# Two of the three PSUM-to-SBUF copies of each map move from ScalarE to VectorE in a five-layer block kernel

## The chip, the cores and the metric

The kernel runs on one core of a Trainium2 chip. The metric is the device time of one execution in microseconds (us). A core has TensorE (PE in the profile; PEld are its weight loads), VectorE (DVE), ScalarE (ACT), GpSimd (POOL) and SyncE (SP). Each engine runs its own list of instructions in order, and they meet only at semaphores. TensorE writes to PSUM; ScalarE and VectorE read PSUM and write to SBUF.

## The reference, cut to what matters

`x` is 128 sequences of 128 output tokens and 64 channels. Five residual layers follow each other: a depthwise convolution with a normalisation, a small Gram-matrix attention, an attention whose keys and values come out of a product-key memory, a second linear attention, and a layer of 8 experts of which 2 are taken. The third one is where the change lies:

```
scores, idx = top_k(sim, 16)                       # of 64 sub-keys, on each of two sides
score = scores[0][..., :, None] + scores[1][..., None, :]
final_scores, pk_idx = top_k(score, 16)            # 16 of the 256 pairs
kv_scores = softmax(final_scores)
k = einsum('bnhk,bnhkd->bnhd', kv_scores, keys_table[ind])     # 8 heads, 4096 rows each
v = einsum('bnhk,bnhkd->bnhd', kv_scores, values_table[ind])
```

So each token needs, for each of 8 heads, a weighted sum of 16 of 4096 table rows.

## The kernel before

Sequences are taken two at a time: 64 pairs, each with 2 x 128 tokens. Three heads of a pair are **gathered**: GpSimd fetches the 16 rows of each token by indirect DMA (tile `gath`), and VectorE multiplies and adds them (L938 to L949). The other five heads are **dense**, numbered 0 to 4: TensorE multiplies all 4096 rows (tile `tab`, streamed from HBM) by a weight matrix that is zero for the rows not taken. A dense head takes 32 chunks of 128 rows, and a chunk is one *beat*: 160 beats for a pair.

The weights of two beats are made in a bank of PSUM, `p_s`, of which there are three: TensorE adds up ranks (L1414), ScalarE turns them into a penalty (L1169), TensorE adds the exponents (L1423), ScalarE writes the exponential to `ew` (L1174), and TensorE multiplies `tab` by it into `p_d` (L1436). ScalarE spends two 128x512 instructions on every two beats.

The input of L1414 and L1423 is the head's **map**, tile `mov`: 1 + 4 blocks of 128x256 fp16. It is made one head ahead, in three fills. TensorE transposes and sums one-hot ranks and score pieces (made by VectorE, tiles `rank_hot` and `pieces`) into the one bank `p_g`, and ScalarE copies the bank to `mov`:

- fill 0: 32 matmuls (L1378), then an ACTIVATE with a bias (L1158), 128x256;
- fill 1: 4 matmuls (L1388), then a plain copy (L1160), 128x512 fp32 to fp16;
- fill 2: 8 matmuls (L1397), then the same copy (L1160).

The bank `p_g` is single. Every fill waits until the copy of the one before has counted up `bank_free`, and a copy waits until the fill has counted up `map_tr`. Between fill 0 and fill 1, `p_g` also carries the finished sum of an earlier head (L1443, emptied by ScalarE in L1188).

The order on each engine is written out by hand. Every stage is a Python generator that yields a due beat before it emits instructions, and `interleave` merges the generators by these numbers. `at_fill` gives the beat of a fill (9.25, 15.25 and 17.25 beats into the head before, later for head 0), and a copy is due 1.15 beats after its fill. Other generators merge into the same three lists: `front` (first two layers of the pair after next), `select` (top-k of the next pair, on VectorE in four rounds L755 to L785 and then L789 to L902), `weigh` (the gathered rows), and `back` (the attention and the last two layers of the pair before). The numbers decide only the order. If an engine runs late, all that stands behind it in its list is late too.

Names that the prediction uses, on VectorE: L755/L780 top-8 search, L785 its indices, L809/L814 search and replacement among the candidate pairs, L859/L865/L869 the choice of the table index, L989 `neg_kmax`, L996 `l_a`, L671 one step of a reciprocal root, L1037 `xn`, L689 `xh`, L966 `row_inv`, L970 `k_t`. On TensorE: L1555 waits for `l_a`, L1566 for `xn`, L1340 for `xh`, L1515 for `prob` of ScalarE (L1242).

Of the kernel before, what the change touches and what calls it, by code (L numbers as in the profile page):

```python
# [14 lines left out]
ACT = mybir.ActivationFunctionType  # L15
# [5 lines left out]
T = T_IN // STRIDE  # L21
# [15 lines left out]
DENSE = 5  # L37
# [81 lines left out]
def at_prep(d, beat):  # L119


    return CHUNKS * ((d - 1) % DENSE) + LAG + beat
# [3 lines left out]
FILLS = ((0, 1), (1, 3), (3, 5))  # L126
# [4 lines left out]
def at_fill(d, part):  # L131
    return at_prep(d, (FILL_AT if d > 0 else FIRST_FILL_AT)[part])
# [16 lines left out]
def mov_slot(d):  # L149

    return 2 if DENSE % 2 and d == DENSE - 1 else d % 2
# [86 lines left out]
def positive(value):  # L238
    return not isinstance(value, int) or value > 0


def build(nc, x, rows, conv_m, attn_w_src, wqpk_t, keys_t, wq, table, wo, wqkv, wout, wr, w1, b1_t, w2, dense_t, out):
    ctx = ExitStack()

    def sb(name, shape, dt=F32):
        return ctx.enter_context(nc.sbuf_tensor(name, shape, dt))

    def sem(name):
        return ctx.enter_context(nc.semaphore(name))

    def psum(name, shape):
        return ctx.enter_context(nc.psum_tensor(name, shape, F32))
# [19 lines left out]
    rank_off = sb("rank_off", [128, 1])  # L272
# [74 lines left out]
    mov = [sb(f"mov{d}", [128, 1 + LAYOUTS, 2 * T], F16) for d in range(MOV_RING)]  # L347
# [62 lines left out]
    p_g = psum("p_g", [128, 512])  # L410
# [40 lines left out]
    bank_free = sem("bank_free")  # L451
    pieces_ready = sem("pieces_ready")
    ranks_ready = sem("ranks_ready")
    map_tr = sem("map_tr")
# [211 lines left out]
    def _(dve):  # L666
        V = nc.vector
# [73 lines left out]
        def select(pair):  # L741
# [158 lines left out]
            for p in range(2):  # L900
                for s in range(SIDES):
                    V.tensor_copy(rank_key[:, DENSE * p:DENSE * p + DENSE, :, s, :],  # L902
                                  top_i[:, s, HEADS * p + GATHERED:HEADS * p + HEADS, :, None]
                                  .to_broadcast([T, DENSE, TOPK, 2]))
            V_sync()
            yield from prepare(pair, 0)

        def prepare(pair, d):
            hots = [rank_hot[p][:, :, :, :].rearrange("t r s (c i) -> t r s c i", i=2) for p in range(2)]
            for p in range(2):  # L910
                yield at_fill(d, 0) + 2 * p - 10.2
                if p == 0 and positive(3 * DENSE * pair.n + 3 * d - 2):
                    dve.wait_ge(map_tr, 3 * DENSE * pair.n + 3 * d - 2)
                shape = [T, TOPK * SIDES, SUBKEYS // 2, 2]
                V.tensor_tensor(hots[p].rearrange("t r s c i -> t (r s) c i"),  # L915
                                iota_k[:, :].rearrange("t (c i) -> t c i", i=2)[:, None, :, :].to_broadcast(shape),
                                rank_key[:, DENSE * p + d, :, :, :].rearrange("t r s i -> t (r s) i")[:, :, None, :]
                                .to_broadcast(shape), ALU.is_equal)
            V_sync()
            for p in range(2):  # L920
                yield at_fill(d, 0) + p - 6.2
                V.tensor_tensor(hots[p][:, :, 0, :, :], hots[p][:, :, 0, :, :],  # L922
                                rank_val[:, DENSE * p + d, :, None, :].to_broadcast([T, TOPK, SUBKEYS // 2, 2]),
                                ALU.mult).then_inc(ranks_ready, 1)

        def prep(pair):
            for d in range(1, DENSE):
                yield from prepare(pair, d)
# [164 lines left out]
    def _(act):  # L1093
        A = nc.scalar
# [10 lines left out]
        for c in range(2):  # L1105
            last = A.copy(score_w[:, 512 * c:512 * c + 512], px[:, c, :])
# [29 lines left out]
        def select(pair):  # L1136
            count = pair.n + 1
            yield EARLY["q_copy"] + 0.8
            act.wait_ge(xh2_tr, count)
            A.copy(xh2_t[pair.par][:, :], p_f[:, 0:128]).then_inc(xh2_t_ready, 1)  # L1140
            for u in range(4):
                yield at_unit(u, 0) - (0.8 if u == 0 else 2.4)
                act.wait_ge(sim_mm, 4 * pair.n + u + 1)
                A.copy(sim[:, u, :, :].rearrange("t h k -> t (h k)"), p_f[:, :]).then_inc(sim_ready, 1)  # L1144
            yield at_select(48.5)
            act.wait_ge(fin_d_ready, count)
            A.activation(fin_e[:, :, :], fin_d[:, :, :], ACT.Exp).then_inc(fin_e_ready, 1)
            yield max(at_select(49.0), BACK["root1"] + 1)
            A.copy(h1[pair.par][:, :, :], h1_new[:, :, :]).then_inc(h1_kept, 1)
            yield from prepare(pair, 0)  # L1150

        def prepare(pair, d):
            for part, (first, last) in enumerate(FILLS):
                yield at_fill(d, part) + (2.15 if part == 0 else 1.15)
                act.wait_ge(map_tr, 3 * DENSE * pair.n + 3 * d + part + 1)
                into = mov[mov_slot(d)][:, first:last, :].rearrange("q a t -> q (a t)")
                if part == 0:
                    A.activation(into, p_g[:, 0:2 * T], ACT.Identity, bias=rank_off[:, 0:1]).then_inc(bank_free, 1)  # L1158
                else:
                    A.copy(into, p_g[:, 0:2 * T * (last - first)]).then_inc(bank_free, 1)  # L1160

        def prep(pair):
            for d in range(1, DENSE):
                yield from prepare(pair, d)
# [487 lines left out]
```

## Time and profile before

| | before |
|---|---|
| median of 3 runs | 11015.43 us (11011.72 to 11017.97) |
| the profiled execution, its own time | 11002.74 us |
| its span, first to last instruction | 11001.0 us |
| TensorE busy | 10047.6 us, 91% |
| VectorE busy | 8710.8 us, 79% |
| ScalarE busy | 7763.9 us, 71% |
| GpSimd busy | 6309.3 us, 57% |
| mean granted TensorE clock | 0.981 |

Busy is the time in which an engine executes something. An engine that is 79% busy over the whole span may be the limit of some stretch of it, so the stretches are read one by one. The profiled execution was 0.1% shorter than the median of the three runs.

### The profile page before, as it was taken

The page shows a single profiled execution, that of the slowest core. Times are in us where ns is not written, and L with a number is a line of the kernel's source. Part 1 is how long each engine was busy: PE and PEld are TensorE (multiplying, and loading weights), DVE is VectorE, ACT ScalarE, POOL GpSimd, SP SyncE. Part 2 cuts the span into 40 slices and gives each one's busy share as a digit, 9 for nine tenths or more (in the row PEclk, how much of TensorE's full clock was granted, in tenths as well). Part 3 has the DMA queues.
Part 4 walks back from the last instruction along what each step waited for, and adds up shares of the span by engine and source line. Part 5 has one row for each costly group of instructions (what it writes and reads, how often), then busy time and mean ns, then how long its engine had stood idle before and what let it go on. Part 6 is the DMA issues. An engine that isn't in the chain of part 4 may idle for free.

```text
span 11001.0 us, 260917 instructions
## 1 busy us (share of the span) xinstructions
PE 10047.6 (91%) x72608; PEld 7627.2 (69%) x72608; DVE 8710.8 (79%) x41793; ACT 7763.9 (71%) x17491; POOL 6309.3 (57%) x6186
## 2 busy tenths in 40 slices
PE   5999989999999999999999999999999999999998
PEld 4766767767677676776776776676767767667666
DVE  7878778788787787887877878878778778787783
ACT  4777767777777777777777777777777777777775
POOL 5655556555555555555555555555555555555553
PEclk9999999999999999999999999999999999999998
DMA  2333333333333333333333333333333333333332
GB/s 77 104 103 102 101 100 104 102 100 105 101 103 102 101 103 102 101 103 102 102 102 101 104 101 99 105 102 102 101 103 103 102 100 104 102 102 101 102 103 71
DMA packets 603741, 1107.29 MB, mean 101 GB/s; under 512 B 158672, under 2 KB 175568, under 8 KB 602192
## 3 DMA queue, kind: packets, MB, share of 16 engines
q1 hardware_dynamic: 405328, 686.35, 20.4%
q0 software_dynamic: 196608, 403.05, 14.0%
q8 instruction: 635, 10.40, 0.4%
q14 instruction: 882, 7.23, 0.2%
q10 hardware_dynamic: 288, 0.27, 0.0%
HBM read 1084.90 MB, written 4.19 MB: 99 GB/s over the span
## 4 chain that ended last, share of the span: by engine, by line
PE 41%; DVE 34%; ACT 11%; issue 7%; DVEq 7%; POOL 0%; ACTq 0%; DMA 0%; POOLq 0%
PE p_d L1436 14%; DVE gath L943 5%; PE p_s L1423 4%; PE p_s L1414 4%; PE p_g L1378 4%; ACT ew L1174 3%; ACT prob L1242 3%; PE p_f L1362 2%; DVE rank_hot L915 2%; PE p_x L1586 2%; PE p_x L1579 2%; DVE cand L814 2%; ACT p_s L1169 1%; DVE idx_f L869 1%; DVE sim L853 1%
## 5 line engine op out<-in xcount | busy, mean ns | idle before, releaser
L654 POOL DMA_INDIRECT gath<-in_table,idx x6144 | 6285.1, 1023 | 4574.1 <-PE p_d L1436 3538.7
L1436 PE MATMUL p_d<-ew,tab 128*128 128x256 f32 x20480 | 6241.5, 387 | 0.9 <-ACT dense_t_sb L1180 0.8
L1174 ACT ACTIVATE ew<-p_s 128x512 f32<-128x512 f32 x5120 | 3089.1, 603 | 1302.8 <-PE p_s L1423 1223.1
L1169 ACT ACTIVATE p_s<-p_s 128x512 f32<-128x512 f32 x5120 | 3060.5, 598 | 1196.5 <-PE p_s L1414 1135.7
L1436 PEld LDWEIGHTS p_d<-ew,tab 128*128 128x128 f32 x20480 | 3146.5, 194 | 157.3 <-issue 22.5
L1423 PE MATMUL p_s<-mov,piece_sel 128*128 128x256 f16 x10240 | 1987.4, 276 | 163.6 <-ACT p_s L1169 163.6
L1414 PE MATMUL p_s<-mov,rank_sel 128*128 128x256 f16 x10240 | 1984.5, 276 | 60.5 <-issue 31.0
L1414 PEld LDWEIGHTS p_s<-mov,rank_sel 128*128 128x128 f16 x10240 | 959.4, 100 | 871.5 <-ACT ew L1174 234.0
L1423 PEld LDWEIGHTS p_s<-mov,piece_sel 128*128 128x128 f16 x10240 | 934.8, 99 | 809.9 <-ACT p_s L1169 250.1
L943 DVE SCALAR_TENSOR_TENSOR gath<-gath,kv_w 128x128 f32<-128x128 f32 x4608 | 1307.8, 345 | 64.2
L915 DVE TENSOR_TENSOR rank_hot<-iota_k,rank_key 128x2048 f16<-128x2048 f16 x640 | 776.8, 1222 | 84.1 <-issue 71.5
L1378 PEld LDWEIGHTS p_g<-ident_rank,rank_hot 128*128 128x128 f16 x10240 | 631.5, 99 | 113.9 <-issue 30.0
L1378 PE MATMUL p_g<-ident_rank,rank_hot 128*128 128x128 f16 x10240 | 688.5, 221 | 4.4 <-DVE rank_hot L922 4.2
L755 DVE MAX8 top<-sim 128x8 f32<-128x64 f32 x2048 | 291.5, 211 | 415.2 <-ACT sim L1144 414.0
L922 DVE TENSOR_TENSOR rank_hot<-rank_hot,rank_val 128x1024 f16<-128x1024 f16 x640 | 424.4, 688 | 29.3 <-issue 0.9
L763 DVE FIND_INDEX8 top_i<-top,sim 128x8 uint32<-128x64 f32 x2048 | 409.8, 219 | 0.0
L785 DVE FIND_INDEX8 top_i<-top,sim 128x8 uint32<-128x64 f32 x2048 | 407.2, 218 | 2.3 <-issue 0.5
L938 DVE TENSOR_SCALAR gath<-gath,kv_w 128x128 f32<-128x128 f32 x1536 | 337.4, 290 | 88.7 <-DMA gath<-in_table,idx 74.0
L771 DVE MATCH_REPLACE8 sim<-top,sim 128x64 f32<-128x64 f32 x2048 | 402.9, 208 | 0.0
L1242 ACT ACTIVATE prob<-p_x,neg_max 128x128 f32<-128x128 f32 x1024 | 375.6, 390 | 11.9 <-DVE neg_max L962 11.9
L1160 ACT CAST mov<-p_g 128x512 f16<-128x512 f32 x640 | 378.4, 591 | 1.1 <-PE p_g L1388 0.6
L671 DVE SCALAR_TENSOR_TENSOR f_tmp<-f_mv,f_rstd 128x2 f32<-128x2 f32 x128 | 20.6, 161 | 365.4 <-ACT f_rstd L1112 356.5
(238 smaller groups left out, 12242.9 us busy)
## 6 DMA issues: line engine op xcount, KB each, us to landing
tab<-in_dense_t SPq DMA_DIRECT2D x2560, 256.0 KB
gath<-in_table,idx POOLq DMA_INDIRECT x6144
xin<-in_x SPq DMA_DIRECT2D x64, 128.0 KB, 2.2
out<-h_out SPq DMA_DIRECT2D x64, 64.0 KB, 1.7
row_consts<-in_rows SPq DMA_DIRECT2D x1, 548.0 KB, 4.2
w_sb<-in_w SPq DMA_DIRECT2D x1, 512.0 KB, 5.9
w_sb<-in_w ACTq DMA_DIRECT2D x1, 256.0 KB, 4.5
gath<-in_wqpk_t SPq DMA_DIRECT2D x1, 256.0 KB, 5.4
```

The source lines that it names most:

```text
L654: G.indirect_dma_start(out=gath[:, slot, k, :], out_offset=None, in_=table[:, :], in_offset=bass.IndirectOffsetOnAxis(ap=idx[pair.par][:, ...
L763: V.max_index(tops_i[:, h, 0:8], tops[:, h, 0:8], sim[:, u, h, :])
L915: V.tensor_tensor(hots[p].rearrange("t r s c i -> t (r s) c i"), iota_k[:, :].rearrange("t (c i) -> t c i", i=2)[:, None, :, :].to_broadca ...
L922: V.tensor_tensor(hots[p][:, :, 0, :, :], hots[p][:, :, 0, :, :], rank_val[:, DENSE * p + d, :, None, :].to_broadcast([T, TOPK, SUBKEYS // ...
L943: V.scalar_tensor_tensor(rows[:, k, :], rows[:, first + k, :], share[:, first + k:first + k + 1], rows[:, k, :], ALU.mult, ALU.add)
L1169: A.activation(bank[:, :], bank[:, :], ACT.Relu, scale=-STEEP).then_inc(penalty_ready, 1)
L1174: A.activation(ew[:, slot:slot + 2, :].rearrange("m c t -> m (c t)"), p_s[u % PS_RING][:, :], ACT.Exp, scale=-1.0).then_inc(weights_ready, 1)
L1242: last = A.activation(prob[:, a, hp, :], px[:, a, T * hp:T * hp + T], ACT.Exp, bias=neg_max[:, h:h + 1], accum_out=row_sum[:, a, hp:hp + 1])
L1378: last = M(p_g[:, T * p:T * p + T], rank_hot[p][:, r, :, :].rearrange("t s i -> t (s i)"), ident_rank[:, r, :], start=(r == 0), stop=(r == ...
L1414: last = M(p_s[u % PS_RING][:, 2 * T * i:2 * T * i + 2 * T], rank_sel[:, k + i, :], mov[mov_slot(d)][:, 0, :], start=(i == 0), stop=False, ...
L1423: last = M(p_s[u % PS_RING][:, 2 * T * i:2 * T * i + 2 * T], piece_sel[:, k + i, :], mov[mov_slot(d)][:, MAP_OF[layout], :], start=False, ...
L1436: M(p_d[:, 0:2 * T], tab[:, u % TAB_RING, i, :], ew[:, c % EW_RING, :], start=(k == 0), stop=(k == CHUNKS - 1)).then_inc(product_done, 1)
```

## The change

VectorE takes over the copies of fill 1 and fill 2 of every dense head; ScalarE keeps the one of fill 0, which has the bias. The due beats are the same. Semaphores and their counts are the same, too: `bank_free` is now counted up by VectorE for two of three fills.

```
@@ vector, prepare(pair, d): behind the two rank_hot products
+            for part in (1, 2):
+                first, last = FILLS[part]
+                yield at_fill(d, part) + 1.15
+                dve.wait_ge(map_tr, 3 * DENSE * pair.n + 3 * d + part + 1)
+                V.tensor_copy(mov[mov_slot(d)][:, first:last, :].rearrange("q a t -> q (a t)"),
+                              p_g[:, 0:2 * T * (last - first)]).then_inc(bank_free, 1)
@@ scalar, prepare(pair, d)
-            for part, (first, last) in enumerate(FILLS):
-                yield at_fill(d, part) + (2.15 if part == 0 else 1.15)
-                act.wait_ge(map_tr, 3 * DENSE * pair.n + 3 * d + part + 1)
-                into = mov[mov_slot(d)][:, first:last, :].rearrange("q a t -> q (a t)")
-                if part == 0:
-                    A.activation(into, p_g[:, 0:2 * T], ACT.Identity, bias=rank_off[:, 0:1]).then_inc(bank_free, 1)
-                else:
-                    A.copy(into, p_g[:, 0:2 * T * (last - first)]).then_inc(bank_free, 1)
+            yield at_fill(d, 0) + 2.15
+            act.wait_ge(map_tr, 3 * DENSE * pair.n + 3 * d + 1)
+            A.activation(mov[mov_slot(d)][:, 0, :], p_g[:, 0:2 * T], ACT.Identity, bias=rank_off[:, 0:1]
+                         ).then_inc(bank_free, 1)
```

In the changed kernel the copy is L929, and line numbers behind it on VectorE are 6 higher. TensorE's, GpSimd's and SyncE's lists keep their order. VectorE's list in the loop over pairs, at the maps of heads 1 and 2, ahead of the change (a round of `select`):

```order
L771 MATCH_REPLACE sim<-top,sim 128x64 x8
L774 SCALAR_TENSOR_TENSOR pieces<-below,pieces 128x10x32
L780 MAX top<-sim 128x8 x8
L785 MAX_INDEX top_i<-top,sim 128x8 x8
L513 REGISTER_ALU
```

The same place with the change (REGISTER_ALU works out the number that the wait asks for):

```order
L774 SCALAR_TENSOR_TENSOR pieces<-below,pieces 128x10x32
L780 MAX top<-sim 128x8 x4
L928 REGISTER_ALU
L929 CAST mov<-p_g 128x512
L780 MAX top<-sim 128x8 x4
L785 MAX_INDEX top_i<-top,sim 128x8 x4
L928 REGISTER_ALU
L929 CAST mov<-p_g 128x512
L785 MAX_INDEX top_i<-top,sim 128x8 x4
```

The first copy stands behind the fourth of eight searches, the second behind the fourth of eight index look-ups. For head 3 the first copy stands just ahead of the first L814, and the second as this piece of VectorE's difference shows, ahead of `neg_kmax`:

```order
-L814 MATCH_REPLACE cand<-fin,cand 128x50 x8
-L989 TENSOR_REDUCE neg_kmax<-p_x 128x1
-L814 MATCH_REPLACE cand<-fin,cand 128x50 x4
-L938 TENSOR_SCALAR gath<-gath,kv_w 128x128 x4
-L943 SCALAR_TENSOR_TENSOR gath<-gath,kv_w 128x128 x4
+L814 MATCH_REPLACE cand<-fin,cand 128x50 x4
+L928 REGISTER_ALU
+L929 CAST mov<-p_g 128x512
+L814 MATCH_REPLACE cand<-fin,cand 128x50 x4
+L995 TENSOR_REDUCE neg_kmax<-p_x 128x1
```

Both copies of head 3 are ahead of everything that leads to `l_a`. VectorE's list at the map of head 4, before the change:

```order
L859 TENSOR_TENSOR sim<-sim,cand_i 128x2496
L938 TENSOR_SCALAR gath<-gath,kv_w 128x128 x4
L1012 REGISTER_ALU
L671 SCALAR_TENSOR_TENSOR b_tmp<-b_mv,b_rstd 128x2
L673 SCALAR_TENSOR_TENSOR b_tmp<-b_tmp,b_rstd 128x2
L675 SCALAR_TENSOR_TENSOR b_rstd<-b_tmp,b_rstd 128x2
L1015 SCALAR_TENSOR_TENSOR xh<-xh,b_rstd,row_consts 128x64 x2
L1017 TENSOR_TENSOR h<-h,xh 128x128
L943 SCALAR_TENSOR_TENSOR gath<-gath,kv_w 128x128 x4
L865 TENSOR_TENSOR sim<-sim 128x48x26
```

And with the change, from behind L859 on:

```order
L928 REGISTER_ALU
L929 CAST mov<-p_g 128x512
L944 TENSOR_SCALAR gath<-gath,kv_w 128x128 x4
L1018 REGISTER_ALU
L671 SCALAR_TENSOR_TENSOR b_tmp<-b_mv,b_rstd 128x2
L673 SCALAR_TENSOR_TENSOR b_tmp<-b_tmp,b_rstd 128x2
L675 SCALAR_TENSOR_TENSOR b_rstd<-b_tmp,b_rstd 128x2
L1021 SCALAR_TENSOR_TENSOR xh<-xh,b_rstd,row_consts 128x64 x2
L1023 TENSOR_TENSOR h<-h,xh 128x128
L949 SCALAR_TENSOR_TENSOR gath<-gath,kv_w 128x128 x4
L928 REGISTER_ALU
L929 CAST mov<-p_g 128x512
```

The first copy comes in ahead of the reciprocal root, the second ahead of L865. For head 0 the first copy stands ahead of L733 and the second behind L683, ahead of an L671.

## Rows read from the trace of the kernel before

**Rows 1.** The page: span, then busy us, share and instructions of each engine.

```profile
span 11001.0 us, 260917 instructions
...
PE 10047.6 (91%) x72608; PEld 7627.2 (69%) x72608; DVE 8710.8 (79%) x41793; ACT 7763.9 (71%) x17491; POOL 6309.3 (57%) x6186
```

**Rows 2.** The page: the chain that ended last, shares of the span by engine.

```profile
PE 41%; DVE 34%; ACT 11%; issue 7%; DVEq 7%; POOL 0%; ACTq 0%; DMA 0%; POOLq 0%
```

**Rows 3.** Groups of VectorE: shapes, count, busy us, mean ns, idle us before.

```profile
L970 DVE TENSOR_TENSOR k_t<-p_x,row_inv 128x512 f32<-128x512 f32 x128 | 87.3, 682 | 18.2 <-PE p_x L1522 13.5
...
L789 DVE CAST sim<-top_i 128x256 f16<-128x256 uint32 x64 | 18.8, 294 | 11.0 <-issue 6.7
```

**Rows 4.** Line L1160: its copies (ns min/median/max), and who waited for them (us, times).

```profile
L1160 ACT CAST mov<-p_g x640: 568/580/629, 135.8 to 10870.1; 128x512 f16<-128x512 f32 x160
...
PEld p_g L1397: 169.6, 257
```

**Rows 5.** Line L1079, once for each pair: ns, first and last start.

```profile
L1079 DVE TENSOR_REDUCE xh<-k_t x64: 1870/1925/1942, 441.9 to 10996.6; 128x128 f32<-128x1024 f32 x64
```

**Rows 6.** One stretch: us, then busy us of PE, PEld, DVE, ACT, POOL; PEclk.

```profile
3378.00:3459.50 81.50, 73.59 (x528) 57.63 (x528) 73.78 (x349) 55.15 (x121) 49.86 (x49) 0.96 0.36 104
```

**Rows 7.** Timeline at the map of head 0: start, us, engine; [idle before].

```profile
3305.21 0.40 PE L1388 MATMUL p_g<-ident_h,pieces 128*128 128x128 f16 x4 [1.70 <-ACT mov L1158]
...
3306.32 0.60 PE L1436 MATMUL p_d<-ew,tab 128*128 128x256 f32 x2
3306.99 0.41 PE L1397 MATMUL p_g<-ident_h,pieces 128*64 128x128 f16 x8
...
3310.32 0.16 DVE L671 SCALAR_TENSOR_TENSOR f_tmp<-f_mv,f_rstd 128x2 f32<-128x2 f32 x1 [5.74 <-ACT f_rstd L1112]
```

**Rows 8.** Timeline at the map of head 1, TensorE and VectorE.

```profile
3334.89 0.39 PE L1388 MATMUL p_g<-ident_h,pieces 128*128 128x128 f16 x4
...
3337.39 0.41 PE L1397 MATMUL p_g<-ident_h,pieces 128*64 128x128 f16 x8
...
3337.22 1.10 DVE L780 MAX8 top<-sim 128x8 f32<-128x64 f32 x8
```

**Rows 9.** Timeline at the map of head 2, TensorE and VectorE.

```profile
3368.67 0.39 PE L1388 MATMUL p_g<-ident_h,pieces 128*128 128x128 f16 x4
...
3369.77 0.60 PE L1436 MATMUL p_d<-ew,tab 128*128 128x256 f32 x2
3370.95 0.41 PE L1397 MATMUL p_g<-ident_h,pieces 128*64 128x128 f16 x8 [0.59 <-ACT mov L1160]
...
3368.36 1.10 DVE L780 MAX8 top<-sim 128x8 f32<-128x64 f32 x8
...
3374.77 1.11 DVE L755 MAX8 top<-sim 128x8 f32<-128x64 f32 x8 [3.58 <-ACT sim L1144]
```

**Rows 10.** Timeline at the map of head 3 and behind it.

```profile
3403.24 0.09 DVE L814 MATCH_VALUE_LOAD cand<-fin,cand 128x8 f32 x1
...
3406.58 0.29 DVE L989 TENSOR_REDUCE neg_kmax<-p_x 128x1 f32<-128x128 f32 x1
...
3419.59 0.80 PE L1555 MATMUL p_x<-l_v_t,l_a 128*128 128x128 f32 x2 [2.16 <-DVE l_a L996]
```

**Rows 11.** Timeline at the map of head 4 and behind it.

```profile
3435.51 0.39 PE L1388 MATMUL p_g<-ident_h,pieces 128*128 128x128 f16 x4
...
3435.03 0.88 DVE L938 TENSOR_SCALAR gath<-gath,kv_w 128x128 f32<-128x128 f32 x4
3436.34 0.16 DVE L671 SCALAR_TENSOR_TENSOR b_tmp<-b_mv,b_rstd 128x2 f32<-128x2 f32 x1 [0.44 <-ACT b_rstd L1112]
...
3451.28 0.38 PE L1566 MATMUL p_x<-ident,xn 128*64 128x128 f32 x2 [1.99 <-DVE xn L1037]
...
3459.51 0.33 PE L1340 MATMUL p_f<-ident,xh 128*128 128x128 f32 x1 [0.60 <-DVE xh L689]
```

**Rows 12.** One stretch behind L1555, columns as in rows 6.

```profile
3420.00:3426.00 6.00, 6.00 (x23) 4.33 (x23) 5.70 (x8) 2.03 (x4) 2.19 (x2) 0.54 0.19 55
```

## The prediction

> **What bounds the kernel now.** I read the page first. TensorE is busy 91% of the span, VectorE 79%, ScalarE 71% [rows 1]. That looks like a kernel bound by TensorE, with room on VectorE for more. But the chain that ended last is on TensorE for 41% and on VectorE and its queue for 34% + 7% [rows 2]: there are stretches in which VectorE is the limit although it is free elsewhere. A line that runs once for each pair starts first at 441.9 and last at 10996.6 us [rows 5]; 63 spaces make 167.5 us a pair. I count 62 whole pairs, since the first and the last run with part of the work missing.
>
> Then I went through one pair (3303 to 3472 us) in the timeline. From 3378.0 to 3459.5 VectorE is busy 73.8 of 81.5 us, more than TensorE [rows 6]; the largest wait inside for another engine is one of 0.44 us [rows 11], the rest of its idle time is short steps between dependent instructions. TensorE waits for VectorE there three times: 2.16 us for `l_a` [rows 10], 1.99 us for `xn` and 0.60 us for `xh` [rows 11]. In the first half of the pair VectorE has real slack: 5.74 us in front of one L671 [rows 7], 3.58 us in front of the last search round [rows 9]. So a copy costs nothing or its full length, by where it stands, and I go through the five maps one by one.
>
> **The price of a copy.** Now: 580 ns on ScalarE, 640 of them [rows 4], 371 us, or 5.8 us a pair. VectorE has no 512-column fp32 copy out of PSUM in this trace. Nearest is L970, which reads 512 fp32 columns of PSUM (and a second operand): 682 ns. The cheapest bound is a CAST of 256 columns that lie in SBUF: 294 ns, L789 [rows 3]. Instructions overlap a little: eight searches, each with its 211 ns, fill 1.10 us [rows 8], so each takes 0.08 us less from start to start. I take 0.60 us of VectorE's time and 0.68 us until the data is there. The low bound reads L789 as 0.15 us fixed and 0.54 ns a column: 0.43 us until landed, 0.35 us of VectorE. I choose the upper one, since L970 has the source and the width of the new copy. VectorE's busy time should rise by some 640 x 0.60 = 384 us, ScalarE's fall by 371.
>
> The Trainium skill speaks against this change here: "VectorE: DVE Perf Modes", section "Specifications", says that VectorE sits closer to SBUF and ScalarE closer to PSUM, and its table on the TRN2 errata gives a PSUM-to-SBUF instruction 120 + N cycles on VectorE at 0.96 GHz and 172 + N on ScalarE at 1.2 GHz, which is an estimate of 658 ns against 570 ns for 512 columns. ScalarE's row agrees (580 ns); by 658 ns the sum below would be 0.1 us a pair smaller.
>
> **Head by head**, in microseconds of that pair. "F" is the end of fill 1. A copy on VectorE starts when VectorE gets there in its list, or at F + 0.06, whichever is later. TensorE starts fill 2 some 0.05 after the copy.
>
> Head 0 [rows 7]. F = 3305.21 + 0.40 = 3305.61; VectorE is idle and would be done at 3306.35. TensorE's last work before fill 2 is a pair of L1436 at 3306.32, which takes 0.43 from start to start (0.60 less one tail), so it can begin fill 2 at 3306.75 where it now begins at 3306.99: gain 0.24. Behind the two copies on VectorE wait L733 and the statistics, up to 2.7 us later than now, and ScalarE's root needs these; but it now takes them more than 5 us after they are made, and the 5.74 us of idle time cover this and the 1.2 us of copies. Without that cover they would cost 1.2.
>
> Head 1 [rows 8]. F = 3335.28, but VectorE stands in its eight searches, which start at 3337.22; the copy comes after four, at 3337.73. It is there at 3338.41, and fill 2 starts at 3338.46 in place of 3337.39: loss 1.07, since TensorE waits for it with all its work behind it. Its own 1.2 us are covered by a wait of VectorE for ScalarE behind the round.
>
> Head 2 [rows 9]. F = 3369.06; VectorE gets there at 3368.87, so it is in time and done at 3369.80. TensorE could begin fill 2 at 3369.77 + 0.43 = 3370.20 in place of 3370.95: gain 0.75. VectorE's 1.2 us vanish in the 3.58 us.
>
> Head 3 [rows 10]. The first copy stands ahead of the L814 of 3403.24, the second ahead of L989. Both lie in the stretch in which VectorE is the limit: 1.20, less some 0.1 for which L989 waits for TensorE now: loss 1.1, which TensorE sees at L1555 as a wait of 3.3 in place of 2.16. The first copy ends about as late as ScalarE's did, so fill 2 is no gain.
>
> Head 4 [rows 11]. F = 3435.90, and VectorE is there earlier; its copy starts at 3435.96, and L938 behind it at 3436.56 where it now starts at 3435.03. With its 0.88 and a step of 0.08 L671 starts at 3437.5 in place of 3436.34: loss 1.17. The second copy adds 0.60. `xn` and `xh` are late by the sum, 1.77, and TensorE waits for them. That fill 2 is earlier by 0.6 gives nothing, as TensorE only waits longer at L1566.
>
> **Sum**: -0.24 + 1.07 - 0.75 + 1.1 + 1.77 = +2.95 us a pair, 62 x 2.95 = 183 us. On the profiled execution, whose own time is 11002.7 us: 11186. It was 12.7 us shorter than the median of the runs; on that median (x 1.0166) I predict **11198 us**. ScalarE's 5.8 us a pair are worth only the 0.99 of heads 0 and 2: elsewhere ScalarE waits for TensorE anyway.
>
> With the low price of a copy the same steps give: head 1 +0.80, head 3 2 x 0.35 - 0.1 = +0.6, head 4 0.92 + 0.35 = +1.27, gains unchanged: +1.68 a pair, 104 us, 11119.
>
> **The rivals.**
>
> *Cheap copies*: VectorE reads PSUM at the rate at which L789 reads SBUF. For it: both are plain casts to fp16. Against: L970, the one row with this source and width, is at more than 1 ns a column. 11119. 10%. The Trainium skill has a rule on it, "VectorE: DVE Perf Modes", section "Why PSUM operands drop a tier": an fp32 operand in PSUM runs at one element a cycle; L970 agrees.
>
> *TensorE's clock falls more often.* Behind the wait of 2.16 us the granted clock is 0.54 over 6 us, that is mostly 1.2 GHz in place of 2.4 [rows 12], while over the whole span it is 0.98. The change lengthens this wait by half, and the one for `xn` by 1.8. If the slow stretch grows in the same measure, 3 us more at half speed cost up to 1.5 a pair, less where VectorE is the limit anyway: up to 93 us more, 11290. For it: the row. Against: in this stretch TensorE has slack, because VectorE sets the end. 18%.
>
> *Hidden after all* (the other side): faster than before. The mechanism is that ScalarE, relieved of 5.8 us a pair, copies `sim` and finishes `prob` earlier; VectorE's rounds start then, so it is in time at head 1 and its long stretch begins earlier by as much as the copies in it cost. Then only the gains stay: -0.99 x 62 = -61 us, 10954. The point from which it decides: `sim` and `prob` have to come 2.9 us earlier. Against: the copy and fill 2 of head 2 are the only place where I find ScalarE behind ahead of `prob`, and that is worth 0.75, which is counted. 6%.
>
> *No difference*: VectorE's delays at heads 3 and 4 are made good by waits of TensorE that would have come anyway, later in the pair, so that losses and gains cancel. It needs 2.9 us of waits on TensorE that don't come from VectorE, behind `xh`; in the timeline from 3459.5 to the next pair's head 0 only the 1.70 us in front of fill 1 of head 0 is such a wait [rows 7], and ScalarE, which ends it, works from what TensorE makes. 6%. That the copies don't move is excluded by the order of the program.
>
> My forecast has 60%. **Range**: 11110 to 11300 us, from cheap copies to the slower clock; 12% lie below, and some at the end above. Within 0.2% (22 us) counts as no change, which is about what a measurement of this kernel can tell. Slower by more than that: 60 + 10 + 18 = 88%; same 6%; faster 6%.
>
> **What would show it.** Copies L929: 0.65 to 0.70 us each, 640 of them (below 0.5: the cheap price). Head 1: TensorE waits in front of fill 2 for a copy of VectorE, about 1 us in most pairs. Heads 0, 2 and 4: that wait is nearly gone. L1555 waits 3 us or more for `l_a`, L1566 and L1340 longer for `xn` and `xh`. VectorE's share of the chain goes up, ScalarE's down. Pairs are 170 to 171 us apart. If head 1's fill 2 is in time, the rounds have started earlier than I think; if the waits at L1555 have not grown, head 3's copies were hidden; if both are as I say and the pair is yet longer, the clock rows tell.

## Result and the profile after

| | before | after |
|---|---|---|
| median (range) | 11013.88 us (11011.72 to 11017.97, 4 runs) | 11183.56 us (11177.47 to 11187.7, 4 runs) |
| ratio | 1 | 1.0154 [1.0141, 1.0166] |
| span of the profiled execution | 11001.0 us | 11179.4 us |
| mean granted TensorE clock | 0.981 | 0.972 |

The change makes the kernel 170 us slower; 11198 was predicted, and the range held it. The page of after, to set beside [rows 1, 2, 4]:

```profile
span 11179.4 us, 260917 instructions
...
PE 10131.6 (91%) x72608; PEld 7675.1 (69%) x72608; DVE 9109.2 (81%) x42433; ACT 7519.6 (67%) x16851; POOL 6370.6 (57%) x6186
...
PE 39%; DVE 37%; ACT 9%; DVEq 7%; issue 7%; DMA 1%; POOL 0%; ACTq 0%; POOLq 0%
...
L929 DVE CAST mov<-p_g 128x512 f16<-128x512 f32 x640 | 437.9, 684 | 399.7 <-PE p_g L1390 359.8
```

A copy takes 684 ns in the mean. VectorE's busy time rose by 398 us (predicted 384), ScalarE's fell by only 244: the lengths of its instructions add up to 394 us less (9080 before, 8686 after), but they overlap. TensorE runs the same 72608 matmuls in 84 us more. Its idle time (span less busy) rose by 178.4 - 84.0 = 94 us.

The map of head 1 after, TensorE and then VectorE, the place of [rows 8]:

```profile
3391.77 0.39 PE L1390 MATMUL p_g<-ident_h,pieces 128*128 128x128 f16 x4
...
3395.34 0.41 PE L1399 MATMUL p_g<-ident_h,pieces 128*64 128x128 f16 x8 [1.00 <-DVE mov L929]
...
3394.09 0.60 DVE L780 MAX8 top<-sim 128x8 f32<-128x64 f32 x4
3394.61 0.67 DVE L929 CAST mov<-p_g 128x512 f16<-128x512 f32 x1
```

Fill 1 ended at 3392.16, but VectorE made four searches first. TensorE stood idle for 1.00 us, which it did not do in the same place before [rows 8].

Six of the waits of the whole run, first of before, then of after (engine, line, for whom: us in total, times, longest):

```profile
PE p_s L1423 <- ACT p_s L1169: 163.6, 127, 2.3
ACT b_log L1277 <- DVE b_var L1027: 154.4, 63, 2.7
ACT fin_d L1147 <- DVE fin_d L822: 146.7, 64, 37.2
PE p_x L1555 <- DVE l_a L996: 133.9, 63, 2.2
PE p_x L1566 <- DVE xn L1037: 99.1, 61, 6.2
PE p_f L1340 <- DVE xh L689: 73.0, 58, 29.9
```

```profile
PE p_s L1425 <- ACT p_s L1171: 341.1, 128, 4.2
ACT b_log L1279 <- DVE b_var L1033: 291.0, 64, 4.8
ACT fin_d L1153 <- DVE fin_d L822: 192.0, 64, 37.2
PE p_x L1557 <- DVE l_a L1002: 134.0, 63, 2.3
PE p_f L1342 <- DVE xh L689: 64.4, 51, 29.9
PE p_x L1568 <- DVE xn L1043: 37.3, 52, 6.5
```

The prediction looked for the losses of heads 3 and 4 in TensorE's waits for `l_a`, `xn` and `xh`. These did not grow. TensorE's wait for ScalarE's penalty grew by 177 us instead, and ScalarE waits for VectorE: 45 us more for `fin_d`, 137 us more for `b_var`. The timeline of after shows the two places, behind the copies of head 3 and behind those of head 4 (ScalarE, then TensorE):

```profile
3473.85 0.42 ACT L1153 ACTIVATE fin_d<-fin_d 128x256 f32<-128x256 f32 x1 [2.51 <-DVE fin_d L822]
...
3474.80 0.39 PE L1425 MATMUL p_s<-mov,piece_sel 128*128 128x256 f16 x2 [1.50 <-ACT p_s L1171]
...
3478.05 0.80 PE L1557 MATMUL p_x<-l_v_t,l_a 128*128 128x128 f32 x2 [2.15 <-DVE l_a L1002]
```

```profile
3504.75 0.20 ACT L1279 ACTIVATE b_log<-b_var 128x2 f32<-128x2 f32 x1 [4.50 <-DVE b_var L1033]
3505.03 0.20 ACT L1281 ACTIVATE b_rstd<-b_log 128x2 f32<-128x2 f32 x1
3505.14 0.58 ACT L1171 ACTIVATE p_s<-p_s 128x512 f32<-128x512 f32 x1
...
3505.77 0.61 PE L1425 MATMUL p_s<-mov,piece_sel 128*128 128x256 f16 x2 [3.87 <-ACT p_s L1171]
3506.17 1.06 PE L1438 MATMUL p_d<-ew,tab 128*128 128x256 f32 x2
...
3510.87 0.62 PE L1568 MATMUL p_x<-ident,xn 128*64 128x128 f32 x2
```

ScalarE's root (L1279, L1281) stands in its list ahead of the penalties of the next beats (L1171). VectorE is late with `b_var`, so ScalarE waits 4.50 us, and TensorE 3.87 us for a penalty that has nothing to do with `b_var`. When TensorE comes to L1568, `xn` is there. Behind the long wait two L1438 take 1.06 us in place of 0.60, and the granted clock is 0.50 from 3506 to 3511 us: 1.2 GHz.

**A measure used below** is TensorE's lateness. Every pair has 320 product matmuls (L1436 before, L1438 after), two for each beat. I counted the start of each from the start of the first one of its pair, took the mean of the 9th to the 56th pair, and subtracted the same number of before, in us. Fill 2 falls on beats 8 (head 1), 40 (head 2), 72 and 104 (heads 3 and 4) and 138 (head 0 of the next map). TensorE waits for the penalty behind `fin_d` at beat 88, for `l_a` at 89, for the penalty behind `b_var` at 114, for `xn` at 118 and for `xh` at 128.

| kernel | beat 20 | 45 | 108 | 130 | 145 | 160 |
|---|---|---|---|---|---|---|
| full change | 1.09 | 0.60 | 0.80 | 2.93 | 2.78 | 2.83 |
| heads 0 and 2 only | 0.00 | -0.49 | -0.63 | -0.80 | -0.95 | -0.88 |
| head 1 only | 1.11 | 1.29 | 1.14 | 1.92 | 1.91 | 2.04 |
| head 1 only, wait filled | 1.12 | 1.21 | 1.15 | 1.28 | 1.28 | 1.41 |
| head 3 only | 0.00 | 0.01 | 1.04 | 1.81 | 1.81 | 1.89 |
| head 4 only | 0.00 | 0.03 | -0.29 | 1.73 | 1.72 | 1.88 |
| heads 3 and 4 | 0.00 | 0.08 | 0.53 | 2.44 | 2.44 | 2.53 |
| full change, wait filled | 1.09 | 0.50 | 0.75 | 3.18 | 3.04 | 3.26 |
| heads 0 and 2, fill 0 of head 0 | 0.00 | -0.40 | -0.78 | -0.30 | -1.68 | -1.43 |

### The profile page after: what moved, and what is told of

Its sections match the earlier page's. It is cut to its first block, busy times and chain, and to the rows that moved or that the text cites. A ratio compares the mean times of both kernels' runs of the same rounds, so it can differ in the third digit from the quotient of the medians.

```text
span 11179.4 us, 260917 instructions
## 1 busy us (share of the span) xinstructions
PE 10131.6 (91%) x72608; PEld 7675.1 (69%) x72608; DVE 9109.2 (81%) x42433; ACT 7519.6 (67%) x16851; POOL 6370.6 (57%) x6186
## 4 chain that ended last, share of the span: by engine, by line
PE 39%; DVE 37%; ACT 9%; DVEq 7%; issue 7%; DMA 1%; POOL 0%; ACTq 0%; POOLq 0%
PE p_d L1438 14%; DVE gath L949 7%; PE p_s L1425 4%; PE p_s L1416 4%; PE p_g L1380 3%; ACT ew L1176 2%; PE p_f L1364 2%; ACT prob L1244 2%; DVE rank_hot L915 2%; PE p_x L1588 2%; DVE mov L929 2%; DVE sim L771 2%; PE p_x L1581 2%; DVE top_i L763 2%; DVE cand L814 2%
## 5 line engine op out<-in xcount | busy, mean ns | idle before, releaser
L1438 PE MATMUL p_d<-ew,tab 128*128 128x256 f32 x20480 | 6310.4, 391 | 0.8 <-ACT dense_t_sb L1182 0.8
L1171 ACT ACTIVATE p_s<-p_s 128x512 f32<-128x512 f32 x5120 | 3049.1, 596 | 1393.4 <-PE p_s L1416 1320.3
L1438 PEld LDWEIGHTS p_d<-ew,tab 128*128 128x128 f32 x20480 | 3183.4, 196 | 165.0 <-issue 22.2
L929 DVE CAST mov<-p_g 128x512 f16<-128x512 f32 x640 | 437.9, 684 | 399.7 <-PE p_g L1390 359.8
L755 DVE MAX8 top<-sim 128x8 f32<-128x64 f32 x2048 | 291.1, 212 | 292.0 <-ACT sim L1150 292.0
L780 DVE MAX8 top<-sim 128x8 f32<-128x64 f32 x2048 | 300.7, 212 | 4.6
```

What stands on the lines that cost most here:

```text
L929: V.tensor_copy(mov[mov_slot(d)][:, first:last, :].rearrange("q a t -> q (a t)"), p_g[:, 0:2 * T * (last - first)]).then_inc(bank_free, 1)
L1171: A.activation(bank[:, :], bank[:, :], ACT.Relu, scale=-STEEP).then_inc(penalty_ready, 1)
L1438: M(p_d[:, 0:2 * T], tab[:, u % TAB_RING, i, :], ew[:, c % EW_RING, :], start=(k == 0), stop=(k == CHUNKS - 1)).then_inc(product_done, 1)
```

## The experiments

**One part of the change at a time.** A table at the top says which fills VectorE copies, ScalarE copies the rest (VectorE's side is shown against the change, ScalarE's, the last two lines, against before):

```
+ON_VECTOR = ((1, 2), (), (1, 2), (), ())      # heads 0 and 2; others likewise
-            for part in (1, 2):
+            for part in ON_VECTOR[d]:
...
+                if part in ON_VECTOR[d]:
+                    continue
```

Heads 0 and 2:

> VectorE copies fills 1 and 2 of heads 0 and 2 only; ScalarE keeps the copies of heads 1, 3 and 4. Theory A (what a copy costs is decided by where it stands in VectorE's list): at these two heads VectorE is idle when the fill ends, so TensorE gets fill 2 earlier by 0.24 and 0.75 us, and the four copies lie in idle time of VectorE: -0.99 us a pair, 62 pairs, -61 us, 10953 us. Faster than both kernels. Theory B (VectorE's busy time is what costs: 2.83 us a pair for ten copies, so 0.28 each): 4 x 0.28 x 62 = +70 us, 11084. Theory C (hidden): no difference.

Measured: 10947.18 us, 0.9938 [0.9924, 0.9951], 68 us faster than before. Theory A holds: four copies on VectorE that are a gain. The size is near the forecast's 61 us partly by luck: the two fills gave 0.15 + 0.49 = 0.64 us a pair in place of 0.99, and the rest of the -0.88 at the end of the pair came elsewhere.

Head 1:

> VectorE copies fills 1 and 2 of head 1 only. Theory A: the first copy waits for four of VectorE's eight searches and TensorE for the copy, +1.07 us a pair, +66 us, 11080 us. Theory B (each copy 0.28): 2 x 0.28 x 62 = +35, 11049. Theory C (TensorE has work elsewhere that makes it up): within 0.2%, under 11036.

Measured: 11139.74 us, 1.0113 [1.0098, 1.0129], +124 us, nearly twice what any theory said. The lateness is 1.11 behind fill 2, as in theory A, and stays until beat 108; then 0.8 comes on top, near `xn`. TensorE's busy time is 60 us up, its idle time 66.

Head 3:

> VectorE copies fills 1 and 2 of head 3 only. Theory A: both copies lie in the stretch in which VectorE is the limit, +1.1 us a pair by the prediction, +68 us, 11082; in the trace of the full change the milestones from head 3's fill 1 to l_a were 1.0 later, +63. Theory B: +35, 11049. Rival: the 1.0 of the full change comes from what the heads before it left late, and then this kernel is within 0.2%.

Measured: 11125.77 us, 1.0101 [1.0086, 1.0117], +110 us. Again 1.04 until beat 108, as theory A has it, and 0.8 more behind it. It is 0.49 from beat 72 on already: TensorE waits for VectorE's copy in front of fill 2 of head 3 itself (25.3 us over 46 waits), which the prediction took to be no later than with ScalarE.

Head 4:

> VectorE copies fills 1 and 2 of head 4 only. Theory A by the prediction: xn and xh late by 1.77 us a pair, +110 us, 11124; by the trace of the full change the milestones from head 4's fill 1 to xh were later by 1.30, +81, 11095. Theory B: +35, 11049. If the four parts add up (-61 + 66 + 65 + 81 to 110 = 151 to 180), they give the 170 of the full change, and the places are independent of each other; a sum well away from 170 would say that one place hands its delay to the next.

Measured: 11120.01 us, 1.0097 [1.0081, 1.0112], +105 us, near the prediction's 110, but not by its path. TensorE's wait for `xn` fell (99.1 to 32.4 us), its wait for the penalty rose (163.6 to 290.7 us), and its busy time is 81.5 us up. How much of this is the slower clock was not taken apart. The four parts give -68 + 124 + 110 + 105 = +271, the whole +170: the places are not independent.

**Is the place in the list the cost?** Head 1 only, its copies due sooner:

```
+SOONER = (0, 1.6, 0, 0, 0)
-                yield at_fill(d, part) + 1.15
+                yield at_fill(d, part) + 1.15 - SOONER[d]
```

> As the kernel with head 1 alone on VectorE (1.0113 of before), but both copies are due 1.6 beats sooner, so the first stands behind the eight replacements and ahead of the eight searches, and the second behind four searches. Theory A (the place in the list is the cost): VectorE gets to the first copy some 1.0 us sooner, at 3336.7 of the pair shown in place of 3337.73, fill 2 starts about where it does with ScalarE, and the 126 us of span that head 1 alone cost are gone: within 0.2% of before, 10993 to 11037 us. Theory B (VectorE's or ScalarE's work costs, wherever it stands): still 1.01, 11110 to 11140.

Measured: 11069.31 us, 1.005 [1.0036, 1.0064]. The lateness behind fill 2 went from 1.11 to 0.27, so the place is what makes fill 2 late; but at the end of the pair it is 1.14, so 0.9 came from elsewhere; TensorE's busy time is 46 us up. Half of theory A.

**VectorE's time alone.** ScalarE keeps all copies, VectorE does work of the like at head 4's places:

```
+            for part in ((1, 2) if d == 4 else ()):
+                yield at_fill(d, part) + 1.15
+                V.tensor_copy(spare[:, :, :], ident[:, None, :].to_broadcast([T, 4, T]))
```

> ScalarE makes all copies as before. VectorE makes two more copies of 512 columns from fp32 to fp16 at the two places of head 4, from a constant in SBUF into a spare tile that nothing reads; they wait for nothing and hold no bank. Theory A (VectorE's time at that place is the cost: b_var comes late, ScalarE's root waits for it with the penalties of the next beats behind it, and TensorE waits for those): nearly the 105 us of head 4 alone, less what a copy from SBUF is cheaper: +60 to +105 us, 11075 to 11120. Rival (the path through the bank, fill and copy and fill, is the cost): no change, under 11037.

Measured: 11080.28 us, 1.0063 [1.0049, 1.0077], +69 us. Without a bank, a wait or a change on ScalarE's copies, two thirds of head 4's loss are there. The rest may be the price (the line's group of this kernel, ns min/median/max, shows a median of 427 ns out of SBUF, from 128 columns read four times, against 691 for the copies out of PSUM in the full change) or the wait for fill 1, which these copies don't have; the run does not part the two. Nor does it show the whole path: ScalarE's wait for `b_var` rose only from 154.4 to 181.0 us, where head 4's copies bring it to 288.5, and TensorE's busy time is 44 us up (518 product matmuls at half speed, 419 before).

```profile
L929 DVE CAST spare<-ident x128: 415/427/535, 238.1 to 10944.0; 128x512 f16<-128x512 f32 x128
```

**The clock.** Of the 20480 product matmuls before, 419 took over 0.5 us (0.63 in place of 0.38); after, it is 718, and 229 of the 299 new ones lie at beats 110 to 119, behind the stall for `b_var`. The full change with that stall filled:

```
+            yield BACK["xn_tr"] - 4.2
+            pe.wait_ge(b_var_ready, 3 * done + 2)
+            for _ in range(24):
+                M(px[:, 1, 0:256], ident_bf[:, :], causal[:, None, :].to_broadcast([T, 2, T]), start=True, stop=True)
```

> The full change, and 24 more matmuls of TensorE for each pair (128x256, bf16, into a part of p_x that is written anew later; nothing uses them), put right ahead of the L1425 at which TensorE stands 3.9 us in the pair shown, until ScalarE's penalty comes. At full clock they fill about 2.6 us of that wait. Theory C (the clock falls to half behind a long wait, and the stretch behind it then runs at half speed, 1.3 us of TensorE's time a pair): with the wait filled the granted clock stays at 1.0 there, L1438 takes 0.60 for two in place of 1.06, and the kernel gains 30 to 84 us on the full change, 11100 to 11155. Rival (VectorE alone sets the end there, the clock costs nothing): within 0.2% of the full change, 11162 to 11206, or slower.

Measured: 11201.82 us, 1.0171 [1.0157, 1.0185], 18 us more than the full change. The clock of the whole run, after and then this kernel, and TensorE's timeline at the same pair:

```profile
core 0: 11179.4 us, clock 0.972
```

```profile
core 0: 11200.1 us, clock 0.981
```

```profile
3507.69 2.78 PE L1575 MATMUL p_x<-causal,ident_bf 128*128 128x256 bf16 x24
...
3511.73 0.39 PE L1432 MATMUL p_s<-mov,piece_sel 128*128 128x256 f16 x2 [1.26 <-ACT p_s L1178]
...
3516.84 0.38 PE L1579 MATMUL p_x<-ident,xn 128*64 128x128 f32 x2 [2.33 <-DVE xn L1044]
```

The clock stays up behind the stall (24 slow matmuls at beats 110 to 119 in place of 332; 433 in all), and nothing is won: TensorE gets to `xn` sooner and waits there, 126.0 us in place of 37.3. At beat 116 its lateness is 2.64 in place of 3.74, at beat 124 it is 3.34 in place of 3.09. In the full change VectorE sets the end of this stretch, and the half-speed stretch lies in time that TensorE has to wait anyway. The new wait for `xn` brings in slow matmuls of its own (56 at beats 120 to 129 in place of 2); it was not filled as well, so this run speaks for the stall at `b_var` alone. The Trainium skill, "TensorE: Matmul & The Clock Gate", section "Terms", prices throttled time at its share of lost pulses; by that the change of the mean clock from 0.981 to 0.972 is worth an estimated 104 us. This run got the clock back and no time, so the measurement decides: here that rule is an upper bound.

**The same for head 1 only**, where TensorE's long wait is the one for `xn` itself. The 16 matmuls stand right ahead of L1575's wait for `xn`, otherwise the edit is the same:

> The kernel with head 1 alone on VectorE (1.0113 of before), and 16 more matmuls of TensorE for each pair (128x256, bf16, into a part of p_x that is written anew; nothing uses them) right ahead of its wait for xn, which is 1.9 us a pair there. That kernel lost 126 us of span, of which TensorE's idle time is 66, as the late fill 2 explains, and TensorE's busy time 60, since L1436 runs at half speed behind the wait for xn. Theory C (the clock falls behind the wait, and the slow stretch costs time wherever VectorE isn't late itself): with the wait filled the slow stretch behind it goes, and the kernel is 30 to 60 us faster than without the matmuls, 11080 to 11110. Rival (as in the filled stall of the full change, VectorE or ScalarE sets the end there): 11130 or more.

Measured: 11093.83 us, 1.0075 [1.0061, 1.0089], 46 us faster than without the 1024 useless matmuls. TensorE at the same pair, with head 1 only and then with the wait filled: wait, stretch behind it, then the rest (us, busy, PEclk, DMA share, GB/s):

```profile
3315.40:3316.60 1.20, 0.01 (x1) 1.00 0.28 84
3316.60:3320.00 3.40, 3.40 (x13) 0.51 0.07 19
3320.00:3326.00 6.00, 6.00 (x38) 1.00 0.43 123
```

```profile
3308.00:3310.20 2.20, 1.94 (x18) 1.00 0.46 144
3310.20:3313.60 3.40, 3.40 (x22) 1.00 0.22 59
```

Behind an idle wait of 2.0 us the granted clock is 0.51 (1.2 GHz, mostly) in the 3.40 us of the second row, with 13 matmuls; behind the filled wait it is 1.00, with 22 in as long a row. The slow product matmuls fell from 559 to 373, the wait for `xn` from 120.6 to 17.3 us, and the lateness stays at 1.1 to 1.4 in all columns of the table. So of head 1's 124 us, 46 are the clock behind `xn`. The 76 us by which this kernel is still slower than before fit the late fill 2: a lateness of 1.12 to 1.41 in 62 pairs is 69 to 87 us.

**Do the losses of heads 3 and 4 add up?**

> VectorE copies fills 1 and 2 of heads 3 and 4, ScalarE those of heads 0 to 2. Theory A by the prediction (VectorE's lateness adds up): 1.1 + 1.77 = 2.87 us a pair, +178 us, 11190. Each alone cost 110 and 105 us: if these add up, +215, 11226. If the half-speed stretch behind xn, which each brings in by itself, counts once, about +60 less than that sum: 11155 to 11165.

Measured: 11158.11 us, 1.0132 [1.0116, 1.0149], +140 us; neither the sum of the parts (215) nor the prediction's 178. One reason is in VectorE's own waits for fill 1, first with head 4 only, then with heads 3 and 4:

```profile
DVE mov L930 <- PE p_g L1397: 63.8, 64, 5.4
```

```profile
DVE mov L930 <- PE p_g L1397: 34.6, 53, 5.4
```

With head 4 only, VectorE comes to the copy early and waits for the fill, 1.0 us a pair. If the copies of head 3 have already made it late, it waits 29.2 / 64 = 0.46 us less: that much of head 3's delay is taken up. A second one may be the slow stretch behind `xn`: product matmuls at half speed were 637 with head 3, 640 with head 4 and 706 with both, so both share one stretch. That head 3 alone pays for it, as head 1 does, is only argued from this; that kernel was not run with a filled wait.

**Versions that beat both kernels.** Heads 0 to 2 on VectorE, head 1's first copy 3.4 beats sooner:

> VectorE copies heads 0, 1 and 2, ScalarE heads 3 and 4. The first copy of head 1 is due 3.4 beats sooner and stands between the two halves of the eight replacements, the second is due 1.6 beats sooner. Theory A: the gain of heads 0 and 2 (-68 us measured) and at head 1 fill 2 starts when the copy is there, some 0.6 us sooner than with ScalarE: -40 more, about 10905 us, faster than all so far. Rival (VectorE's six copies now cost more than they give, since head 1's stand in a round of searches that TensorE waits for): 10947 or slower.

Measured: 10985.24 us, 0.9974 [0.9964, 0.9983]: 38 us worse than heads 0 and 2. My expectation was wrong on fill 2 of head 1, whose lateness is 0.00: the row of it before shows no idle time ahead [rows 8], so TensorE comes there when its own list lets it, and an earlier copy gives nothing. The loss against heads 0 and 2 lies near `xn`: from beat 108 to 130 the lateness rises by 0.32 where it falls by 0.17 with heads 0 and 2 alone, and 603 product matmuls are at half speed in place of 454. No run takes this apart.

Fill 0 of head 0 on VectorE too, besides heads 0 and 2:

```
+                if part == 0:
+                    V.tensor_scalar(into, p_g[:, 0:2 * T], rank_off[:, 0:1], None, ALU.add).then_inc(bank_free, 1)
```

> The kernel with heads 0 and 2 on VectorE (0.9938 of before), and VectorE also makes the copy of fill 0 of head 0, with the addition of the bias. TensorE waits 1.70 us in front of fill 1 of head 0 for ScalarE's copy of fill 0, and VectorE is idle for 5 us there. Theory A: the copy starts when fill 0 ends, and fill 1 is 0.5 to 1.1 us sooner: 31 to 68 us, 10880 to 10916. Rival (the time goes back at the next thing that ScalarE or VectorE finishes, since TensorE then only waits later in the pair): 10947 as before.

Measured: 10905.02 us, 0.9901 [0.9884, 0.9917]. The 1.70 us in front of fill 1 [rows 7] are gone, and the lateness drops by 1.38 between beats 130 and 145 (by 0.15 with heads 0 and 2 alone). But some 0.5 is lost again near `xn`, where the wait rose from 91.6 to 125.2 us. So that wait is filled, as above:

> The kernel with heads 0 and 2 and fill 0 of head 0 on VectorE (0.9901 of before), and the 16 matmuls of TensorE that nothing uses ahead of its wait for xn, which is 125 us there, 2.0 a pair. Theory C: with the wait filled the clock stays up behind it; L1436 matmuls at half speed (539) go down by some 150 to 200, TensorE spends 30 to 50 us less on its own work, and the kernel is that much faster, 10855 to 10880 us. Rival: xn of VectorE comes when it comes and xh sets the end behind it, so 10905 or more.

Measured: 10887.84 us (10885.59 to 10890.92), 0.9884 [0.9867, 0.99]. 17 us less than without; the ranges of the two kernels don't touch, though the intervals of their ratios do. The slow product matmuls fell from 539 to 297. It is the fastest of the study, 1.2% under before and 2.6% under the full change.

## Why the prediction was right, and where it was not

**The price** was right: 0.68 us for a copy, 384 us forecast, 398 measured. That rules out the cheap copies. The Trainium skill, "VectorE: DVE Perf Modes", section "Why PSUM operands drop a tier", says that fp32 out of PSUM goes at the slowest tier; the medians of 427 ns from SBUF and 691 ns from PSUM for 512 columns agree.

**Heads 0, 1 and 2** were right by mechanism and about right by size, by the lateness in the full change: head 0 -0.15 (predicted -0.24), head 1 +1.09 (+1.07), head 2 -0.49 (-0.75). Heads 0 and 2 alone gave 68 us of gain for 61 forecast, so the cover of VectorE's idle time is there; that the sizes are so near is in part luck, since the fills themselves gave 0.64 of the 0.99.

**Heads 3 and 4** are the term that was mis-sized. They took 2.93 - 0.60 = 2.33 us a pair in the full change, and 1.1 + 1.77 = 2.87 were forecast. The step that failed is the loss of 1.17 at the first copy of head 4: it compares the copy's start at F + 0.06 = 3435.96 with an L938 that started at 3435.03, so 0.93 of it is a wait of VectorE for the fill. A VectorE that head 3 has made 1.1 late does not wait that long; the runs show 0.46 less of it. Both delays can't be counted in full. The sum of all heads is 2.83 measured for 2.95 forecast, since heads 0 and 2 gave less than forecast too: part of the nearness is luck.

**Where the loss would show** was wrong. I read only who waits for VectorE on TensorE. ScalarE waits for it too, at `fin_d` and `b_var`, and has TensorE's penalties behind these in its list. So much of VectorE's delay reached TensorE through ScalarE, ahead of `l_a` and `xn`, and TensorE's waits for these stayed or fell. By the prediction's own test ("if the waits at L1555 have not grown, head 3's copies were hidden") the profile would have been misread; the runs of head 3 say that they were not hidden.

**The clock** fell as that rival said, 0.981 to 0.972, but cost the full change nothing that filling the stall at `b_var` could get back, since the wait for `xn` follows. It does cost behind the wait for `xn`, as with head 1 alone. That is why head 1 alone costs more than its share in the whole, and likely why head 3 does.

**Hidden after all** and **no difference** fell with the result. ScalarE's relief was worth only the gains at heads 0 and 2, as forecast.

## What to carry to other kernels

Where an instruction moves to another engine, price it at each place where it lands: the same copy was a gain where VectorE waited anyway and cost up to a microsecond and more where it was the limit. Two delays that follow each other on one engine don't fully add up if there is a wait between them, so count a wait within a term apart from the work. Look for the late result in every engine's list, since an unrelated instruction behind a wait carries the delay to a third engine.

## Hardware behaviour that was not expected

Matmuls whose results nothing uses made a kernel faster: 1024 of them in TensorE's wait for `xn` took 46 us off the kernel with head 1 only (clock 0.977 to 0.983), and the same kind of filling, 1536 matmuls, won nothing in the full change although the clock rose from 0.972 to 0.981. In the full change TensorE ran into VectorE's late `xn` right behind the filled wait; with head 1 only the filled wait was the one for `xn` itself.
